# Splitting an expert's weights at a fixed two tiles before its own first tile

### What is the reference?

```python
def _clamped_swiglu(x, wg, wu, wd):
    g = jnp.clip(x @ wg.T, -ALPHA, ALPHA)
    u = jnp.clip(x @ wu.T, -ALPHA, ALPHA)
    return jax.nn.silu(g) * u @ wd.T
scores = jnp.sqrt(jax.nn.softplus(flat @ router_w.T))
_, idx = jax.lax.top_k(scores + expert_bias, K)
topv = jnp.take_along_axis(scores, idx, axis=1)
topv = topv / (topv.sum(axis=-1, keepdims=True) + 1e-20)
probs = zeros.at[tokens, idx].set(topv)
def body(acc, xs):                      # over the experts
    wg, wu, wd, p = xs
    return (acc + p[:, None] * _clamped_swiglu(flat, wg, wu, wd), None)
out = sum over experts + _clamped_swiglu(flat, shared_gate_w, shared_up_w, shared_down_w)
```

### What does the change do?

Before, the first tile of an expert e carries the event "split expert e+2", as far as there is such an expert. After, the event "split expert e" stands at the tile two ahead of e's own first tile. For an expert whose two predecessors have one tile each, both tables have the same entry; for others the split begins later than it did, and never less than two tiles ahead. The steps that act on the events, the loads and the places are as they were. Experts 0 and 1 are split ahead of the loop in both.

```diff
         AHEAD = 2
+        BEGIN = 2
...
-                link(ve.tensor_copy(needs, ps[0:1, 5, 0:MAXT]), ve.memset(etab[:, :, :], 0), ve.memset(nxt[:, 0:1], 1.0))
+                link(ve.tensor_copy(needs, ps[0:1, 5, 0:MAXT]), ve.memset(etab[:, :, :], 0))
                 link(ve.tensor_scalar(ex, needs, float(NE - 1), None, ALU.min))
 
                 link(ve.tensor_tensor(nxt[:, 1:], ex[:, 1:], ex[:, 0:MAXT - 1], ALU.is_gt),
-                     ve.tensor_scalar(needs, ex, float(AHEAD), None, ALU.add), ve.tensor_copy(tend_i[:, 0:NE], cnt[0:1, 1, :]),
-                     ve.tensor_copy(etab[:, 0, 0:MAXT], ex))
-                link(ve.tensor_tensor(nxt, nxt, needs, ALU.mult))
-                link(ve.tensor_scalar(needs, nxt, float(NE), None, ALU.is_lt),
+                     ve.scalar_tensor_tensor(out=needs, in0=ex, scalar=float(AHEAD), in1=ex, op0=ALU.is_ge, op1=ALU.mult),
+                     ve.tensor_copy(tend_i[:, 0:NE], cnt[0:1, 1, :]), ve.tensor_copy(etab[:, 0, 0:MAXT], ex))
+                link(ve.tensor_tensor(etab[:, 1, 0:MAXT - BEGIN], nxt[:, BEGIN:], needs[:, BEGIN:], ALU.mult),
                      ve.tensor_scalar(tend_i[:, NE:NE + 1], tend_i[:, NE - 1:NE], 1, None, ALU.add))
-                link(ve.tensor_tensor(etab[:, 1, 0:MAXT], nxt, needs, ALU.mult),
-                     ve.tensor_single_scalar(tend_i[:, NE:NE + 1], tend_i[:, NE:NE + 1], 1, ALU.arith_shift_right))
+                link(ve.tensor_single_scalar(tend_i[:, NE:NE + 1], tend_i[:, NE:NE + 1], 1, ALU.arith_shift_right))
                 ve.tensor_scalar(tend_i[:, NE:NE + 1], tend_i[:, NE:NE + 1], -2, None, ALU.add).then_inc(tables_ready, 1)
```

### What does the profiler show before the change?

How to read it: one execution, slowest core, us unless ns; L and a number is a source line. 1 busy time by engine, 2 the same in 40 slices (tenths; PEclk the granted TensorE clock), 3 DMA queues, 4 the chain that set the end, 5 groups by cost and what they waited for, 6 DMA issues and landing times.

```text
span 915.8 us, 15415 instructions
## 1 busy us (share of the span) xinstructions
PE 784.3 (86%) x3592; PEld 570.2 (62%) x3594; DVE 576.6 (63%) x1154; ACT 372.2 (41%) x641; POOL 306.4 (33%) x234
## 2 busy tenths in 40 slices
PE   3799999989985889888999986989999989999800
PEld 1677888878652434464877765767677767777700
DVE  3745553268686526676676666667776776767448
ACT  3432232221243441104556555556565656555400
POOL 1000000015745100001465553555655555556400
PEclk9899999999997899899999998999999999999965
DMA  9607300050115112101588887788898888877588
GB/s 343 257 1 267 79 1 1 0 207 1 47 47 186 56 46 58 46 25 58 95 233 214 202 242 228 190 219 184 227 239 182 225 237 193 219 175 171 94 248 324
DMA packets 55115, 138.88 MB, mean 152 GB/s; under 512 B 7536, under 2 KB 7664, under 8 KB 54576
## 3 DMA queue, kind: packets, MB, share of 16 engines
q1 hardware_dynamic: 37088, 94.99, 28.7%
q0 software_dynamic: 18000, 43.54, 25.6%
HBM read 99.72 MB, written 38.80 MB: 151 GB/s over the span
## 4 chain that ended last, share of the span: by engine, by line
PE 61%; DVE 14%; DMA 12%; issue 4%; ACT 3%; POOL 2%; DVEq 1%; SPq 1%; ACTq 0%; POOLq 0%
PE ps L732 14%; PE ps L734 13%; PE ps L733 13%; PE ps L747 6%; DMA w_big<-in_down_dram 5%; DMA work<-h_rows,stage 4%; PE ps L910 3%; PE ps L875 3%; PE ps L976 2%; PE ps L759 2%; PE ps L727 2%; DMA expert_sums<-scratch,stage 1%; DVE w_big L1389 1%; DMA w_big<-in_wmod_dram 1%; DVE w_qh L1473 1%
## 5 line engine op out<-in xcount | busy, mean ns | idle before, releaser
L479 POOL DMA_INDIRECT expert_sums<-scratch,stage x80 | 163.2, 2040 | 147.2 <-ACT scratch L689 136.9
L732 PE MATMUL ps<-hi_ring,xgT_hi 128*128 x320 | 137.0, 428 | 8.9 <-DVE w_big L1389 6.8
L459 POOL DMA_INDIRECT work<-h_rows,stage x81 | 81.2, 1003 | 148.6 <-DVE stage L1352 72.7
L734 PE MATMUL ps<-hi_ring,xgT_lo 128*128 x320 | 126.7, 396 | 0.0
L733 PE MATMUL ps<-w_big,xgT_hi 128*128 x320 | 126.3, 395 | 0.0
L1389 DVE TENSOR_TENSOR w_big<-w_big,hi_ring (+1 forms) x64 | 112.2, 1758 | 4.8 <-issue 4.8
L649 ACT ACTIVATE hi_ring<-w_big (+1 forms) x64 | 94.6, 1482 | 28.4 <-SPq L355 20.8
L693 ACT ACTIVATE work<-work 128x256 f32<-128x256 f32 x80 | 33.3, 416 | 122.7 <-DVE work L1427 122.7
L419 POOL TENSOR_TENSOR xs<-xs,scratch 128x512 f32<-128x512 f32 x12 | 15.7, 1314 | 198.4 <-DVEq L1241 198.4
L732 PEld LDWEIGHTS ps<-hi_ring,xgT_hi 128*128 128x128 f32 x320 | 60.7, 190 | 31.0 <-issue 21.5
L732 PE MATMUL ps<-hi_ring,actT_hi 128*128 x160 | 66.9, 418 | 4.5 <-DVE actT_lo L1435 2.8
(11 more groups left out here) (221 smaller groups left out, 1511.7 us busy)
## 6 DMA issues: line engine op xcount, KB each, us to landing
w_big<-in_gate_dram SPq DMA_DIRECT2D x32, 512.0 KB, 5.6
w_big<-in_up_dram SPq DMA_DIRECT2D x32, 512.0 KB, 6.7
w_big<-in_down_dram SPq DMA_DIRECT2D x32, 512.0 KB, 8.5
expert_sums<-scratch SPq DMA_DIRECT2D x1, 4352.0 KB, 17.1
xs<-in_x_dram SPq DMA_DIRECT2D x4, 1024.0 KB, 10.4
h_rows<-work SPq DMA_DIRECT2D x4, 1024.0 KB, 4.2
expert_sums<-scratch SPq DMA_DIRECT2D x16, 256.0 KB, 2.0
w_qh<-expert_sums SPq DMA_DIRECT2D x8, 512.0 KB, 9.9
```

Of the source, the lines that this page charges most:

```text
L459: pool.indirect_dma_start(out=xg[:, par, :], out_offset=None, in_=h2_dram, in_offset=bass.IndirectOffsetOnAxis(ap=stage[:, par, 0:1], axis ...
L479: pool.indirect_dma_start(out=acc_dram[par], out_offset=bass.IndirectOffsetOnAxis(ap=stage[:, par, 1:2], axis=0), in_=ye[:, par, :], in_of ...
L732: pe.matmul(out, hi, w_hi, start=first, stop=False)
L734: return pe.matmul(out, lo, w_hi, start=False, stop=last)
```

### How fast was the old version?

| | before |
|---|---|
| median of 3 runs | 922.42 us (920.38 to 924.29) |
| the profiled execution's own time | 917.57 us |
| its span in the trace | 915.8 us |
| TensorE busy | 784.3 us, 86% |
| VectorE busy | 576.6 us, 63% |
| ScalarE busy | 372.2 us, 41% |
| GpSimd busy | 306.4 us, 33% |
| granted TensorE clock, mean | 0.952 of full speed |
| chain that ended last | TensorE 61%, VectorE 14%, DMA 12%, issue 4% |

### Faster or slower?

Slower: a run takes 13.5% more time than it did.

| | before | after |
|---|---|---|
| median | 923.36 us (4 runs, 920.38 to 925.01) | 1046.63 us (4 runs, 1042.45 to 1053.21) |
| ratio to before | | 1.1351, 95% interval 1.1308 to 1.1395 |
| span in the trace | 915.8 us | 1046.1 us |
| granted TensorE clock, mean | 0.952 | 0.906 |
| first matmul of the first expert tile to that of the last (80 tiles) | 428.59 to 862.05 us: 433.5 us | 429.86 to 992.69 us: 562.8 us |

The kernel is 13.5% slower. Of the 130.3 us that the span grew, 129.4 us lie in the experts' stretch. From here on lines are numbered one higher down to the table and one lower behind it.

A forecast was written before the change was run, and what follows sets the result against it. TensorE was taken to set the pace in the experts' tiles; 87 us of new waits - 14 absorbed - 20.8 of load waits returned = about +52, shaded to +46: 968 us, range 935 to 994.

The forecast's parts named there:

- waits on the split, net of the one before: Experts' tiles: TensorE waits for VectorE's second half split at a new expert's first tile; 28 waits of 3.1 us, 87 us.
- absorbed by slack, and load waits returned: Experts' tiles: 14 us of waits absorbed, ScalarE's 20.8 us of load waits returned, and shading from +52 to +46 us.
- the one wait before: TensorE's single 6.8 us wait behind a late split, taken as probably a consequence of ScalarE's 20.8 us of load waits.
- The strongest way to the other side: TensorE's slack mostly absorbs the waits; load waits and late gathers return some 25 us, 897 us; faster by over 0.5%: 0.1.

### Why the direction was right and the size wrong

The prediction was slower, 968 us in a range of 935 to 994, and 1046.63 us were measured: +123 us where +46 was forecast. The main cause of the outcome is the one that it named: with the event two tiles ahead, VectorE's second half split ends after TensorE wants the expert. TensorE waits 30 times, 113.3 us in all, where it had waited once, 6.8 us. With the event three tiles ahead and nothing else changed the kernel took 916.73 us, 0.9961 of the kernel before; with the event at two tiles and VectorE's second half moved into the event's own step it took 932.83 us, 1.0112 of it. What failed is the sum: one term was left out, one was too small, and one too large. In the experts' stretch, which grew by 129.4 us (the last row is what remains of that beside the other two):

| term | forecast | measured |
|---|---|---|
| waits on the split, net of the one before | +87 us | 113.3 - 6.8 = +106.5 us |
| clock behind the waits | 0 | +46.4 us |
| absorbed by slack, and load waits returned | -14 - 20.8 - 6 = about -41 us | 129.4 - 106.5 - 46.4 = -23.5 us |

- **The step left out: the clock.** The prediction took TensorE's standing still as the whole price of a wait. In 25 of the 30 tiles behind a wait matmuls followed at 0.43 us instead of 0.23, the lower level of 1.2 GHz, and the first tiles of experts took 6.55 us in the mean instead of 5.25. With 30 matmuls of no use in the place of each wait, the waits stayed as long (9.05 us for the tile that ends in one, 9.16 without), the granted clock of the experts' stretch rose from 0.89 to 1.00, first tiles took 4.92 us, the stretch fell from 562.8 to 516.4 us, which is the 46.4 us of the table, and the time fell from 1046.63 to 1000.38 us. The Trainium skill (TensorE: Matmul & The Clock Gate, "HAM oscillation — how this bites in real kernels") describes a loop in which every wait for a DMA throttles the clock, so that each next group of matmuls starts at the low rate. Here the waits are for VectorE, and the clock fell behind 25 of 30 of them, not behind all. The trace of the kernel before had shown it once. Its timeline of TensorE, behind the only long wait on a split:

```profile
560.07 0.79 PE L732 MATMUL ps<-hi_ring,xgT_hi 128*128 x1 [6.76 <-DVE w_big L1389]
560.66 0.63 PE L733 MATMUL ps<-w_big,xgT_hi 128*128 x1
561.09 0.63 PE L734 MATMUL ps<-hi_ring,xgT_lo 128*128 x1
561.52 0.63 PE L732 MATMUL ps<-hi_ring,xgT_hi 128*128 x1
561.94 0.63 PE L733 MATMUL ps<-w_big,xgT_hi 128*128 x1
```

  Starts 0.43 us apart stood there to be read, behind the very wait that the prediction quoted.
- **The term too small: the wait.** The prediction had 28 waits of 3.1 us, and there were 30 of 3.78. The chain on VectorE was sized right: from the clip's start to the end of the second half 3.35 us before (644.06 to 647.41 us), 3.36 after (646.30 to 649.66). The two ends were not. From the split's end to TensorE's first matmul pass another 0.48 us, and TensorE was done with the old tile 0.09 us after the clip began (646.39 us), while the prediction counted from a start 0.23 us after it. 3.36 + 0.48 - 0.09 = 3.75 us is the wait of the one of the 30 whose second half ends at 649.66 us. The count was two short because all 30 events now stand two tiles ahead of a need; that one of them had done so before takes no wait away.
- **The row that was misread: the one wait before.** The prediction took TensorE's 6.8 us as probably a consequence of late loads. About half of it was the wait that the change was about to make thirty times. It is the wait for the one expert whose event does not move, as its two predecessors have one tile each. In the kernel before:

```profile
555.64 1.48 ACT L649 ACTIVATE hi_ring<-w_big  x1 [4.20 <-SPq L355]
...
557.46 0.43 DVE L1431 TENSOR_TENSOR work<-work 128x256 f32<-128x256 f32 x1 [3.66 <-ACT work L693]
557.88 3.43 DVE L1389 TENSOR_TENSOR w_big<-w_big,hi_ring  x2
```

  ScalarE waited 4.20 us for a load, so VectorE's gate, which usually waits 0.48 us for ScalarE, waited 3.66. An estimate from these rows is that 3.66 - 0.48 = 3.2 us of the 6.76 were the load's and 3.6 us VectorE's own chain. In the changed kernel, where no load is late, the wait for this same split was 3.47 us. So the price of the new wait, with the clock behind it, stood in the trace of the kernel before.
- **The term too large: what comes back.** The load waits of ScalarE (20.8 us) did go, and the tiles that neither end in a wait nor follow one fell from 5.38 to 4.97 us in the mean. But 23.5 us came back in all, not 41; how much of that is due to the loads no run shows. There is little slack that absorbs the waits: the tiles ahead of a first one grew by 9.16 - 5.49 = 3.67 us, almost the whole wait. And a load wait that goes does not return its length: with the event three tiles ahead the load waits fell from 20.8 to 11.5 us, and three tiles that had held such waits became 7.0 us shorter together, but 72 others grew by 6.0 us, and the experts' stretch was 433.2 us long against 433.5 before. What a wait of an engine that feeds the pace-setter is worth is read from the pace-setter's own waits.
- **The strongest way to the other side** was that slack absorbs the waits and the loads give back 25 us, 897 us. It did not happen; even with the waits gone and fewer load waits the kernel took 916.73 us.

### What carries over to other kernels?

Where work is made ahead in parts, the lead has to be counted from the part that is made last, on the engine that makes it, with all that stands ahead of it in that engine's step: here an event two tiles ahead left the second half 3.8 us too late, and one tile more took off 130 us. A wait that is new on a dense TensorE costs its length and can cost a stretch at the lower clock behind it; price both, from any one such wait that the trace already shows (here 3.8 us each and some 1.5 us behind it in the mean, 46.4 us over 30). A shorter wait can be spared the second price: with both halves made in the event's own step, 30 waits of 1.6 us on another operand left the clock of the experts' stretch at 0.99.

### What did the runs show of the hardware?

Waits of nearly the same length did not all cost the clock: behind 3.55, 3.69, 3.70 and 3.58 us the next tile ran in 4.9 us at the higher level, while behind others of 3.56 and 3.57 us it took 6.5 us and showed matmuls at 0.43 us. Shorter waits differed as well: behind one of 2.42 us for a split the clock stayed, and behind one of 2.38 us, for the gate, in the kernel with the event three tiles ahead, matmuls followed at 0.43 us. Within one tile the lower level could also come late: after the wait that ended at 650.14 us the first matmuls followed at 0.23 us with a granted clock of 1.00, and from 651.5 to 654.8 us it was 0.50. And matmuls whose results nobody reads, in the place of the waits, made the changed kernel faster by 46 us with nothing else changed.
